# Bulk loads of an eight-core transformer kernel cut into pieces and issued by one engine

## The chip, the cores and the metric

The kernel runs on one Trainium2 chip, on all eight NeuronCores (die 0: cores 0 to 3, die 1: cores 4 to 7). Every core runs the same program. The metric is the device time of the slowest core, in microseconds; lower is better. A core has five engines with instruction streams of their own: TensorE (PE), VectorE (DVE), ScalarE (ACT), GpSimd (POOL) and SyncE (SP), and 16 DMA engines that serve what SP, ACT and POOL issue.

## What is computed

Two layers over 4096 tokens of width 128 (32 sequences of 128), each a gated cross-attention to a context of 77 rows of width 64 and then a gated feed-forward stage. Layer 0's is a mixture of eight experts (top 2), layer 1's a product-key memory whose queries are normalised over all tokens.

```python
x = x + tanh(g_xattn[0]) * attention0(layernorm(x), ctx)            # 16 heads of 8
x = x + tanh(g_ffn[0])   * experts(layernorm(x), W_router, W1, W2)  # 8 experts of 512, top 2
x = x + tanh(g_xattn[1]) * attention1(layernorm(x), ctx)
x = x + tanh(g_ffn[1])   * product_keys(layernorm(x), w_q, keys, down_embed, up_embed)
```

## The kernel before

Each core holds all 32 token tiles of 128 tokens in SBUF (X) and computes both attentions and the expert stage for all of them; only the last stage is for the core's own four tiles. The inputs are rotated so that a core's own tiles are tiles 0 to 3. No core waits for another.

An attention layer is a software pipeline over the 32 tiles. Step t of PE: the first half of the scores of tile t+1 (line 908), the transposed probabilities of t, the value products of t+1 (888 and 889, read ctxT), `pre` of t+2 (a transpose, 877, and the context product, 879, which waits for the context of t+2), the rest of the scores, `query` (898) and the weighted values (941, 947). ACT copies PSUM results (691, 693, 703, 713, 743) and takes the exponentials (721); DVE does the maxima, the shift and the normalisation, POOL the masks of the keys (539) and the powers for the layer norms. In layer 0 routing runs along: DVE's `route_apply` fills a ring of 12 rows XR, SP stores them to x_rows in HBM, and POOL sends token numbers to id_rows by indirect DMA (570). In layer 1 POOL fetches two expert outputs per tile (550), and DVE's `combine` adds them to X three tiles ahead. Between the layers lie the end of routing and 71 blocks of 128 rows of the expert stage (`turn_x` 1084, `hidden` 1095, `outs` 1106).

The order of all of it is written out by hand per engine, with semaphores. Contexts have two buffers ctxT0 and ctxT1 of 58 KB: SP's `ctx_load` (433) of tile t waits for the value products of tile t-2 (`v_proj`), and `pre` of tile t reads it one step later.

Who loads what:

- SP at the start: tokens of tiles 0 to 3 (423), ident and wk0 (425), context 0, bqk0, wq0, wv0, bv0 (439), context 1, wo0 (442), the first expert matrix w1 in one DMA of 2 MB (443), and the write of the id table (445). Then, per tile, a context and, in layer 0, a row store (456); between the layers the 71 stores of expert outputs (449).
- ACT at the start: hmask and rmask (673); after it has waited for all eight first-stage loads (`first_loaded`), five small loads (gates, cst, wr, br, bo, line 678), and only then its first activation (table load and copy, line 691). After tile 0's query copy the tokens of tiles 4 to 31 in one DMA of 1.8 MB in pieces of 512 bytes (750). In steps 0, 1 and 2 of layer 0 three, three and one of `moe_loads` (767): wq1, wk1, wv1; wo1, b1T, b2 (512 KB); w2, the second expert matrix, 2 MB. In steps 0, 1 and 2 of layer 1 likewise `peer_loads`: wqp and wqT (1 MB each), keysT (256 KB); gam, bet, downT (512 KB); up (512 KB). The memory of these lies over that of the expert stage, so ACT first waits for `combined`.

Readers: DVE waits for `x_loaded1` at step 1 (before the statistics of tile 4), for `w1_loaded` and `moe_loaded` before the expert stage, for `peer_loaded` in step 28 of layer 1; PE for `moe_loaded` before the expert stage and `peer_loaded` after the last attention tile. POOL waits for `small_loaded` after the masks of tiles 0 and 1.

## Time and profile before

| | us |
|---|---|
| runs of the kernel | 803.48, 818.56, 811.82 |
| median | 811.82 |
| profiled execution: span of the slowest core (6) | 802.7 |
| profiled execution: spans of all cores | 771.4 to 802.7 |

The profile is of one execution. The span is from the first to the last instruction of the core; the record holds no other time for that execution, so what lies around the span in a run can only be set against the three runs. Times in the rows count from the start of the span. L888 is line 888 of the kernel before; PEld is the weight load of PE; "q" (ACTq, SPq) marks an engine's queue of DMA issues; an arrow in brackets names what ended the idle time ahead of an instruction. A matmul on 32-bit data stands in the rows as two.

### The profile page before, as it was taken

What the parts mean: (1) busy time and instruction counts of PE and PEld (TensorE: products, weight loads), DVE (VectorE), ACT (ScalarE), POOL (GpSimd) and SP (SyncE); (2) the same over time, 40 slices, a digit from 0 to 9 for tenths busy, and PEclk for the clock granted to TensorE, in tenths of its full rate; (3) what the DMA queues carried; (4) which work ended last, traced back from release to release, by engine and by line L of the source; (5) the groups of instructions that cost most, each with busy time, mean ns of one, the idle gap of its engine ahead of it and who ended that gap; (6) DMA issues with size and microseconds to landing.
All of it is one profiled execution on the core that took longest, in us unless ns stands there. A gap on an engine that the chain in (4) does not pass through costs nothing.

```text
span 802.7 us, 21005 instructions; the slowest of 8 cores (771.4 to 802.7 us)
## 1 busy us (share of the span) xinstructions
PE 683.1 (85%) x6600; PEld 582.9 (73%) x6600; DVE 559.5 (70%) x2040; ACT 433.2 (54%) x1178; POOL 410.2 (51%) x666
## 2 busy tenths in 40 slices
PE   3889999999986169999994799999998998928988
PEld 2768777777765059999993577777777777706978
DVE  1767888888784456666663678888788887389862
ACT  2767777777763024444441577777677766111131
POOL 4333566666664655555533466677667653301521
PEclk9999999999997579999998899999999999855575
DMA  7520000000000012232261411111111100000000
GB/s 192 141 89 21 20 15 21 21 21 21 21 12 8 20 44 73 69 73 71 71 54 44 172 53 27 31 27 27 28 27 30 28 20 2 1 0 1 1 8 7
DMA packets 32449, 32.31 MB, mean 40 GB/s; under 512 B 8550, under 2 KB 28263, under 8 KB 31831
## 3 DMA queue, kind: packets, MB, share of 16 engines
q1 hardware_dynamic: 22194, 13.71, 6.7%
q0 software_dynamic: 6368, 8.89, 5.7%
q10 hardware_dynamic: 3781, 8.38, 3.3%
q8 instruction: 56, 0.92, 0.5%
q14 instruction: 50, 0.41, 0.2%
HBM read 23.78 MB, written 7.18 MB: 39 GB/s over the span
## 4 chain that ended last, share of the span: by engine, by line
PE 60%; DVE 14%; ACT 8%; issue 8%; DMA 5%; another core or an unknown queue 2%; POOL 1%; ACTq 1%; SPq 0%; DVEq 0%; POOLq 0%
PE S L908 13%; PE S L1095 8%; PE B L1106 8%; ACT G L713 6%; PE PT L925 5%; PE B L879 3%; PE B L1218 3%; PE PT L1218 3%; DVE E L1344 3%; PE B L888 2%; DMA ctxT<-in_ctxT 2%; PE PT L922 2%; PE B L889 2%; DVE mx L1333 2%
## 5 line engine op out<-in xcount | busy, mean ns | idle before, releaser
L908 PE MATMUL S<-Kbd,G 128*128 128x308 f32 x512 | 166.5, 450 | 19.9 <-ACT G L713 17.2
L908 PEld LDWEIGHTS S<-Kbd,G 128*128 128x128 f32 x512 | 90.9, 197 | 46.3 <-ACT G L713 23.0
L713 ACT ACTIVATE G<-B,bqk 32x128 f32<-32x128 f32 x256 | 91.8, 359 | 57.6 <-PE B L898 52.3
L743 ACT ACTIVATE PTs<-PT 128x512 f32<-128x512 f32 (+1 forms) x192 | 94.6, 524 | 27.7 <-PE PT L925 25.2
L1344 DVE TENSOR_TENSOR E<-S,mx 128x512 f32<-128x512 f32 (+1 forms) x256 | 108.3, 464 | 0.2
L1333 DVE TENSOR_REDUCE mx<-S 128x8 f32<-128x616 f32 x128 | 99.8, 780 | 11.6 <-PE S L908 11.5
L580 POOL DMA_INDIRECT Xg<-x_rows,order x71 | 72.3, 1018 | 66.1 <-PE PT L1084 55.3
L539 POOL TENSOR_TENSOR Kbd<-KT,hmask 128x308 f32<-128x308 f32 x64 | 45.0, 704 | 94.8 <-ACT KT L693 93.9
L721 ACT ACTIVATE E<-E 128x616 f32<-128x616 f32 x128 | 85.1, 710 | 4.2 <-DVE E L1344 2.7
L947 PE MATMUL B<-Vbd,PTs 128*64 128x18 f32 x2048 | 80.5, 211 | 1.8 <-issue 1.8
L550 POOL DMA_INDIRECT YG<-y_rows,slot_i x64 | 63.0, 985 | 32.2 <-DMA y_rows<-ysb 16.5
L947 PEld LDWEIGHTS B<-Vbd,PTs 128*64 128x64 f32 x2048 | 71.2, 138 | 10.5 <-issue 3.1
L925 PE MATMUL PT<-ident,E 128*128 128x128 f32 x512 | 78.7, 277 | 0.1
L1095 PE MATMUL S<-XT,w_now 128*128 128x128 f32 x568 | 76.6, 279 | 0.9 <-ACT XT L793 0.8
L1106 PE MATMUL B<-w,HT 128*128 x568 | 75.3, 276 | 1.2 <-issue 1.1
L570 POOL DMA_INDIRECT id_rows<-ids,row_u x64 | 64.0, 1000 | 16.6 <-issue 16.6
L925 PEld LDWEIGHTS PT<-ident,E 128*128 128x128 f32 x512 | 62.0, 143 | 13.5 <-ACT E L721 6.3
L1095 PEld LDWEIGHTS S<-XT,w_now 128*128 128x128 f32 x568 | 70.2, 195 | 2.1 <-DVE w_now L1689 1.2
L1106 PEld LDWEIGHTS B<-w,HT 128*128 128x128 f32 x568 | 69.1, 192 | 1.6 <-issue 1.5
L1696 DVE TENSOR_SCALAR HT<-S,b1T 128x128 f32<-128x128 f32 x142 | 43.3, 345 | 32.3 <-issue 19.0
L801 ACT ACTIVATE HT<-S,b1T 128x128 f32<-128x128 f32 x142 | 44.4, 363 | 34.5 <-issue 25.2
L1353 DVE TENSOR_TENSOR Vbd<-B,rmask 104x128 f32<-104x128 f32 x64 | 18.6, 291 | 49.7 <-ACT Vbd L703 36.2
(231 smaller groups left out, 1348.8 us busy)
## 6 DMA issues: line engine op xcount, KB each, us to landing
y_rows<-ysb SPq DMA_DIRECT2D x71, 64.0 KB
ctxT<-in_ctxT SPq DMA_DIRECT2D x64, 58.0 KB
w<-in_w SPq DMA_DIRECT2D x1, 2048.0 KB, 11.3
w<-in_w ACTq DMA_DIRECT2D x1, 2048.0 KB, 11.0
x_rows<-shared SPq DMA_DIRECT2D x32, 64.0 KB, 2.0
Xg<-x_rows,order POOLq DMA_INDIRECT x71
id_rows<-ids,row_u POOLq DMA_INDIRECT x64
YG<-y_rows,slot_i POOLq DMA_INDIRECT x64
```

Of the source, the lines that this page charges most:

```text
L570: nc.gpsimd.indirect_dma_start(out=id_rows, out_offset=bass.IndirectOffsetOnAxis(ap=row_u[:, c, t:t + 1], axis=0), in_=ids[:, t:t + 1], in ...
L580: nc.gpsimd.indirect_dma_start(out=Xg[b % NX][:], out_offset=None, in_=x_rows, in_offset=bass.IndirectOffsetOnAxis(ap=order[:, b:b + 1], a ...
L713: cp = nc.scalar.activation(QZ[tile.par][rows, q, :], B6[rows, 0:P], ACT.Identity, bias=bqk[l][rows, 0:1])
L721: nc.scalar.activation(e, e, ACT.Exp, scale=SCALE).then_inc(s["e_ready"], 1)
L743: nc.scalar.activation(PTs[q][0:rows, 0:blocks, :], PTB[b][0:rows, 0:blocks * P].rearrange("p (h n) -> p h n", h=blocks), ACT.Copy).then_i ...
L908: mm = nc.tensor.matmul(SB[b][:, q % 2, 0:QH * LK], QZ[tile.par][:, q, :], Kbd[tile.par][:].rearrange("p h k -> p (h k)"), start=True, sto ...
L925: tr = nc.tensor.transpose(bank[:, P * j:P * j + P], e[:, q // 2, P * j:P * j + P], ident[:])
L947: mm = nc.tensor.matmul(B7[m:m + TOKM, cols], pT[:, j, m:m + TOKM], Vmain[tile.par][:, cols], start=(q == 0 and j == 0), stop=(q == 2 and ...
L1095: mm = nc.tensor.matmul([S0, S1][f // 2][:, b % 2, P * (f % 2):P * (f % 2) + P], w1_now[b % 2][:, P * f:P * f + P], XT[b % 2][:], start=Tr ...
L1106: mm = nc.tensor.matmul([B6, B7][b % 2][:, 0:D], HT[b % 2][:, f, :], w2[:].rearrange("p e f d -> p (e f d)")[:, bass.ds(e * DFF + f * D, D ...
L1333: nc.vector.tensor_reduce(m.rearrange("p (q h) -> p q h", q=2), sc, AX.X, ALU.max).then_inc(s["smax_ready"], 1)
L1344: sub = nc.vector.tensor_tensor(e, sc[:, :, :, k0:k1], mq[:, :, :, None].to_broadcast([P, 2, QH, k1 - k0]), ALU.subtract)
```

## The change

All loads named above go to SP, except wq1, wk1, wv1, wo1, b1T and b2, which ACT still issues, two in each of steps 0 to 2 of layer 0.

- The five small loads stand on SP behind context 1 with wo0; between them stands the first piece of the remaining tokens. ACT goes from its wait for `first_loaded` to its first activation.
- The tokens of tiles 4 to 31 are seven pieces of four tiles (256 KB); the pieces after the first are issued behind the contexts of tiles 2, 6, 10, 14, 18 and 22, with two semaphores in turn. DVE waits at steps 1, 5, 9, ... for the piece of the next four tiles.
- The expert matrices are loaded expert by expert: w1's part and w2's part (256 KB each) behind the contexts of tiles 8, 10, ..., 22.
- The last stage's weights are 15 loads (wqp and wqT in quarters of 256 KB, downT and up in halves of 256 KB, keysT, gam, bet whole), one behind the context of each tile 2 to 16 of layer 1, after a wait of SP for `combined`.

```diff
@@ -71,6 +71,9 @@
 POOL_PARTS = 4
+
+XCHUNKS = TILES // CT - 1
+W_AT, PEER_AT, N_PEER = 8, 2, 15
 PSCALE = float(2 ** 14)
@@ -367,7 +370,7 @@
         s = {n: sem(n) for n in (
-            "x_loaded0 x_loaded1 first_loaded small_loaded moe_loaded peer_loaded ctx_loaded0 ctx_loaded1 w1_loaded "
+            "x_loaded0 x_loaded1 x_loaded2 first_loaded small_loaded moe_loaded peer_loaded ctx_loaded0 ctx_loaded1 w1_loaded w2_loaded "
             "consts_set bo_scaled bo_added iota_set wva_set tanh_set "
             "stats_ready statsp_ready mv_ready mvp_ready veps_ready vepsp_ready rstd_ready rstdp_ready xn_ready x_updated "
@@ -425,6 +428,24 @@
                 sp.dma_start(dst, src).then_inc(s["first_loaded"], 16)
             sp.wait_ge(s["wva_set"], 1)
+            def x_load(k):
+
+                t0 = CT * (k + 1)
+                sp.dma_start(X[:, t0:t0 + CT, :], xd[:, t0:t0 + CT, :]).then_inc(s[f"x_loaded{1 + k % 2}"], 16)
+
+            def expert_load(e):
+
+                f = slice(DFF * e, DFF * e + DFF)
+                sp.dma_start(w1[:, f], dram["w1"][:, f]).then_inc(s["w1_loaded"], 16)
+                sp.dma_start(w2[:, e], dram["w2"][:, e]).then_inc(s["w2_loaded"], 16)
+
+            quarters = [slice(PH // 4 * n, PH // 4 * (n + 1)) for n in range(4)]
+            halves = [slice(EHI // 2 * n, EHI // 2 * (n + 1)) for n in range(2)]
+            peer_loads = [(keysT[:], dram["keysT"]), (gam[:], dram["gam"]), (bet[:], dram["bet"]),
+                          *((wqp[:, n], dram["wqp"][:, n]) for n in quarters), *((wqT[:, n], dram["wqT"][:, n]) for n in quarters),
+                          *((downT[:, n], dram["downT"][:, n]) for n in halves), *((up[:, n], dram["up"][:, n]) for n in halves)]
+            assert len(peer_loads) == N_PEER
+
             for l in range(LAYERS):
                 def ctx_load(tile):
@@ -439,8 +460,11 @@
                 if l == 0:
-                    sp.dma_start(wo[0][:], dram["wo0"]).then_inc(s["small_loaded"], 16)
-                    sp.dma_start(w1[:], dram["w1"]).then_inc(s["w1_loaded"], 16)
+                    for dst, src in [(gates[:], dram["gates"]), (wo[0][:], dram["wo0"]), (bo[:], dram["bo"])]:
+                        sp.dma_start(dst, src).then_inc(s["small_loaded"], 16)
+                    x_load(0)
+                    for dst, src in [(cst[:], dram["cst"]), (wr[:], dram["wr"]), (br[:], dram["br"])]:
+                        sp.dma_start(dst, src).then_inc(s["small_loaded"], 16)
                     sp.wait_ge(s["zeros_set"], 1)
...
                 if l == 1:
@@ -450,6 +474,14 @@
                         ctx_load(Tile(t // 2, t % 2))
+                    if l == 0 and t % CT == 2 and 1 <= (t + 2) // CT < XCHUNKS:
+                        x_load((t + 2) // CT)
+                    if l == 0 and t >= W_AT and (t - W_AT) % 2 == 0 and (t - W_AT) // 2 < EXPERTS:
+                        expert_load((t - W_AT) // 2)
+                    if l == 1 and t == PEER_AT:
+                        sp.wait_ge(s["combined"], 1)
+                    if l == 1 and 0 <= t - PEER_AT < N_PEER:
+                        sp.dma_start(*peer_loads[t - PEER_AT]).then_inc(s["peer_loaded"], 16)
                     if l == 0 and t >= STORE_LAG:
...
                         sp.wait_ge(s["xr_ready"], k + 1)
@@ -464,7 +496,7 @@
         N_FIRST, N_SMALL = 8, 6
-        N_MOE, N_PEER = 7, 7
+        N_MOE = 6
         @block.gpsimd
         def _(pool):
@@ -673,14 +705,9 @@
             act.wait_ge(s["first_loaded"], 16 * N_FIRST)
-            for dst, src in [(gates[:], dram["gates"]), (cst[:], dram["cst"]), (wr[:], dram["wr"]), (br[:], dram["br"]),
-                             (bo[:], dram["bo"])]:
-                act.dma_start(dst, src).then_inc(s["small_loaded"], 16)
             act.wait_ge(s["consts_set"], 1)
             moe_loads = [(wq[1][:], dram["wq1"]), (wk[1][:], dram["wk1"]), (wva[1][0:DC, :], dram["wv1"]), (wo[1][:], dram["wo1"]),
-                         (b1T[:], dram["b1T"]), (b2[:], dram["b2"]), (w2[:], dram["w2"])]
-            peer_loads = [(wqp[:], dram["wqp"]), (wqT[:], dram["wqT"]), (keysT[:], dram["keysT"]), (gam[:], dram["gam"]),
-                          (bet[:], dram["bet"]), (downT[:], dram["downT"]), (up[:], dram["up"])]
+                         (b1T[:], dram["b1T"]), (b2[:], dram["b2"])]
             for l in range(LAYERS):
                 def xk_evac(tile, l=l):
@@ -746,9 +773,6 @@
                 xk_evac(Tile(0, 0))
                 q_evac(Tile(0, 0))
-                if l == 0:
-                    act.dma_start(X[:, 4:TILES, :], dram["x"].rearrange("(t p) d -> p t d", p=P)[:, 4:TILES, :])\
-                        .then_inc(s["x_loaded1"], 16)
                 xk_evac(Tile(0, 1))
...
                 q_evac(Tile(0, 1))
@@ -761,10 +785,8 @@
                             nc.scalar.activation(tg[:], gates[:], ACT.Tanh).then_inc(s["tanh_set"], 1)
-                        if tile.t == 0 and l == 1:
-                            act.wait_ge(s["combined"], 1)
-                        for dst, src in (moe_loads, peer_loads)[l][3 * tile.t:3 * tile.t + 3]:
-                            act.dma_start(dst, src).then_inc(s[("moe_loaded", "peer_loaded")[l]], 16)
+                        for dst, src in moe_loads[2 * tile.t:2 * tile.t + 2] if l == 0 else ():
+                            act.dma_start(dst, src).then_inc(s["moe_loaded"], 16)
                     pt_evac(tile, 0)
...
                         ot_evac(tile + -1)
@@ -1109,6 +1131,7 @@
                         mm.then_inc(s["y_done"], 1)
                     pe.wait_ge(s["moe_loaded"], 16 * N_MOE)
+                    pe.wait_ge(s["w2_loaded"], 16 * EXPERTS)
                     pe.wait_ge(s["eb_ready"], 1)
                     expert = {}
@@ -1419,8 +1442,9 @@
                     if has(tile + 3):
-                        if at == 1 and l == 0:
-                            dve.wait_ge(s["x_loaded1"], 16)
+                        if at % CT == 1 and l == 0:
+                            k = at // CT
+                            dve.wait_ge(s[f"x_loaded{1 + k % 2}"], 16 * (k // 2 + 1))
                         ln_stats(tile + 3, l)
...
                         slot_cast(c)
@@ -1707,7 +1731,7 @@
                     expert = {}
-                    dve.wait_ge(s["w1_loaded"], 16)
+                    dve.wait_ge(s["w1_loaded"], 16 * EXPERTS)
                     w1_copy(0)
...
                     for b in range(BLOCKS):
```

## Rows read from the trace of the kernel before

**Rows 1.** Cores: span from first to last instruction, mean granted TensorE clock

```profile
core 0: 777.2 us, clock 0.910
core 1: 771.7 us, clock 0.912
core 4: 802.3 us, clock 0.910
core 5: 801.5 us, clock 0.908
core 6: 802.7 us, clock 0.908
core 7: 800.1 us, clock 0.915
```

**Rows 2.** Page part 2, core 6, 40 slices of 20 us: DMA tenths, GB/s

```profile
DMA  7520000000000012232261411111111100000000
GB/s 192 141 89 21 20 15 21 21 21 21 21 12 8 20 44 73 69 73 71 71 54 44 172 53 27 31 27 27 28 27 30 28 20 2 1 0 1 1 8 7
```

**Rows 3.** Line L888 in layer 1, core 2, then core 6 (ns min/median/max, first, last start)

```profile
L888 PE MATMUL B<-wva,ctxT x64: 273/275/582, 426.5 to 641.1; 65*128 65x128 f32 x64
...
L888 PE MATMUL B<-wva,ctxT x64: 272/275/583, 442.4 to 671.9; 65*128 65x128 f32 x64
```

**Rows 4.** Timeline of core 6 (start, duration in us), start of the kernel

```profile
6.93 0.36 ACTq L678 DMA_DIRECT2D gates<-in_gates  x1
7.32 0.71 PE L879 MATMUL B<-ctxT,wk 64*128 64x77 f32 x2
10.73 1.28 ACT L691 ACT_TABLE_LOAD   x1 [10.73 <-issue]
12.03 0.28 ACT L691 ACTIVATE xnT<-B 128x128 f32<-128x128 f32 x1
```

**Rows 5.** Timelines of cores 5, 7 and 4; line L888 of core 4

```profile
9.76 1.28 ACT L691 ACT_TABLE_LOAD   x1 [9.76 <-issue]
...
9.80 1.28 ACT L691 ACT_TABLE_LOAD   x1 [9.80 <-issue]
...
23.47 2.39 PE L908 MATMUL S<-Kbd,G 128*128 128x308 f32 x4 [1.61 <-issue]
...
L888 PE MATMUL B<-wva,ctxT x6: 273/418/582, 15.0 to 35.7; 65*128 65x128 f32 x6
```

**Rows 6.** Chain of cores 6 and 0; timeline and line L888 of core 6

```profile
38.14 9.01 DMA ctxT<-in_ctxT
...
37.93 9.40 DMA ctxT<-in_ctxT
...
47.19 0.44 PE L879 MATMUL B<-ctxT,wk 64*128 64x77 f32 x2 [2.02 <-DMA ctxT<-in_ctxT]
48.94 2.26 PE L908 MATMUL S<-Kbd,G 128*128 128x308 f32 x4
...
L888 PE MATMUL B<-wva,ctxT x4: 273/275/356, 37.5 to 44.6; 65*128 65x128 f32 x4
...
L888 PE MATMUL B<-wva,ctxT x4: 275/316/357, 44.4 to 55.3; 65*128 65x128 f32 x4
```

**Rows 7.** DMA issues: count, KB each, us to landing

```profile
w<-in_w SPq DMA_DIRECT2D x1, 2048.0 KB, 11.3
x_rows<-shared SPq DMA_DIRECT2D x32, 64.0 KB, 2.0
```

**Rows 8.** Waits of SP's queue, core 6, 60 to 240 us (total, times, longest)

```profile
SPq L433 <- PE B L889: 140.2, 24, 6.4
```

**Rows 9.** Layer 1's first tiles on core 6: timeline, line L888

```profile
460.48 0.44 PE L879 MATMUL B<-ctxT,wk 64*128 64x77 f32 x2 [0.97 <-DMA ctxT<-in_ctxT]
...
L888 PE MATMUL B<-wva,ctxT x4: 273/274/275, 451.6 to 458.9; 65*128 65x128 f32 x4
...
L888 PE MATMUL B<-wva,ctxT x4: 273/274/275, 458.8 to 468.2; 65*128 65x128 f32 x4
```

## The prediction

> **What bounds the kernel now.** I read the views in this order. First the spans of the cores [rows 1]: the time is that of the slowest core, and all four cores of die 1 (800.1 to 802.7 us) end some 28 us behind those of die 0, at nearly the same mean granted clock (0.908 on core 6, 0.912 on core 1). Then the page's slices [rows 2]: the DMA engines are busy at 7, 5 and 2 tenths in the first three slices and near 0 or 1 for the rest of layer 0, and a second burst of 172 GB/s stands in slice 23. So loads can matter in two places only: the first 60 us, and the start of layer 1's attention. Between the first and the last value product (L888) of layer 1 lie 214.6 us on core 2 and 229.5 on core 6 [rows 3]: the slow die loses half of its 28 us there, spread over tiles, in a place that no load marks. I treat that as a property of the execution, not of this change, and come back to it as a rival.
>
> At the start PE has finished tile 0's first products at 8.03, but ACT, which must take them out of PSUM, first issues five small DMAs, from 6.93 on, and on core 6 only then begins its table load (10.73, 1.28 us) and the first copy (12.03) [rows 4]. PE, POOL and DVE all wait for it. On cores 5 and 7 the same issues are done earlier: the table load starts at 9.76 and 9.80 [rows 5].
>
> Then the bulk: behind the 2 MB second expert matrix that ACT issues in its third step, a context that SP issued at 38.14 lands 9.01 us later, and its product waits 2.02 us, until 47.19; the four score products after it then take 2.26 us [rows 6]. That is the lower of the two clock levels (1.2 GHz) after the idle time; core 4's first ones took 2.39, also at the lower level [rows 5].
>
> **The change, part by part.**
>
> *Small loads off ACT.* Removed from ACT ahead of its first copy: 5 issues, 6.93 to 10.73, 3.8 us. The copy can then start neither before the product it reads (8.03) nor before 6.93 + 1.28 = 8.21; so near 8.25 instead of 12.03 [rows 4]: 3.8 us on core 6, and by the table loads' starts 2.8 on core 5 and 2.9 on core 7 [rows 4, 5]. Everything after hangs on this copy, so I count all of it; the table load itself stays. The five go to SP behind the second context, with the output weights and one 256 KB piece of tokens: seven issues, then the write of the id table. At ACT's pace (five in 3.8 us) these eight take 6.1 us. They hold back what is behind them on SP, the third context, which waits for PE's first value product anyway (15.0 on core 4 [rows 5], some 11.2 then): SP, which now begins the last of its first-stage issues before ACT's 6.93, is free near 12, so the third context may go out 1 us after that product; its reader comes only a tile later, so 0, at worst 1 us. The last small load now stands behind 2 MB of expert weights; then some 0.6 MB stand ahead of it, and at the 186 GB/s of the expert matrix (2048 KB in 11.3 us) [rows 7] that is 3.4 us. Its first reader on the path is POOL, behind the mask product of tile 1; a wait of POOL there would delay tile 2's mask, and I expect it shorter than now.
>
> *Tokens.* One issue of ACT, in its queue beside running activations, becomes seven pieces on SP, at the second to 22nd tile; each is issued several tiles before VectorE's statistics read it. The new wait on DVE has behind it the layer norm of three tiles ahead; with that lead it costs 0. If a piece were late, the price would be a landing (at 186 GB/s 1.4 us for 256 KB, beside the 2.0 that 64 KB take [rows 7]).
>
> *Expert matrices.* 4 MB that now move in two bursts become eight times two pieces of 256 KB, one pair every second tile from tile 8 to 22. First gain: no burst in front of a context. On core 6 the tile with the wait takes 10.9 us by L888 (44.4 to 55.3) against 7.1 for the one before (37.5 to 44.6) [rows 6]: 3.8, the 2.02 of idle time and 1.8 from the lower clock behind it. First cost: SP issues two more DMAs per second tile, 1.5 us at ACT's pace; from 60 to 240 us it waits for PE's value product 24 times, 5.8 us each [rows 8], so 0 us. The pieces' first use is after routing, past the end of the layer's tiles. 512 KB at 186 GB/s are 2.8 us of a tile's 7: the next context, issued one tile later, finds the queue empty. Bounds: 0 from the idle engines (0 to 1 tenths in slices 4 to 12 [rows 2]), and 3.8 per tile if each pair did to a context what the burst did; I take 0, since the burst was eight to sixteen times as large.
>
> *Last-stage weights.* In layer 1 ACT issues seven before the PSUM copies of its first three steps, beside running exponentials, and there PE, not ACT, is late; their removal gives 0, at most the 3.8 us that five issues cost in a row at the start. The burst held a context on core 6 by 0.97 us, and that tile took 9.4 us against 7.3: 2.1 [rows 9]. Fifteen issues move to SP at one per tile from tile 2 to 16, 256 KB each at most; the first reader is DVE in step 28. The wait for the first combined tile is already met when SP comes to it, since the context issued just before needs a later product. Remaining ACT issues in layer 0 (six instead of seven, over three tiles): 0.
>
> The Trainium skill ("DMA: Bandwidth & Descriptors", Rules for kernel authors; Anatomy of one DMA) speaks against the change: it wants DMAs of at least 1 MiB and puts a fixed cost of about 2 us on each. The trace agrees on the size of that cost (2.0 us to landing for 64 KB [rows 7]). If that cost of the two pieces of a pair did not overlap, the pair would hold the queue for 6.8 us instead of 2.8, nearly the tile's 7, and the blocked case below would come near; the sum by overlap stays as it is.
>
> **Sum on the profiled execution (span 802.7 us).** Core 6: 3.8 + 3.8 + 2.1 = 9.7, to 793.0. Core 4, which was no earlier at the table load than core 6: 3.8, to 798.5. Core 7: 2.9, to 797.2. Core 5: 2.8, to 798.7. The slowest is then core 5, and the gain 4.0 us; it would be 9.7 if the slowest core stayed the one with the waits. Core 4 also lost time at the start, but not to a DMA: its scores stayed at the lower clock level longer [rows 5]. That I leave in. In executions whose slowest core carries waits the gain is nearer to the upper figure, so I take 5.0. The record has no separate time for the profiled execution; its span is 9.1 us under the median of the three runs shown (811.8) and 0.8 under their lowest, and I subtract from the median: 811.8 - 5.0 = 806.8 us.
>
> **Rivals.**
>
> *Absorbed.* Something that the change doesn't touch eats the earlier start. For it: core 6 carries 9.7 us more of waits and start than the sum leaves it, core 5 only 2.8, and yet they end 1.2 us apart [rows 1], so on this die most of a delay is made good later; and the late clock of core 4 can fall on any core. Gain 0 to 2, time 810.8. Against it: on die 0 cores 0 and 1 end 5.5 us apart [rows 1], and core 0 is the one with a 9 us context landing at tile 5 as on core 6 [rows 6], so there a shift is kept. Chance 0.17.
>
> *The pieces block the contexts.* All bulk now stands in SP's own queue ahead of the next context. If a context landed as late as the 9.0 us of tile 5, each of the 8 tiles with a pair would cost 3.8 us: 30 - 5, time 837. It decides when 570 KB need more than a tile's 7 us, below 81 GB/s per core; the expert matrix got 186 and slice 1 had 192 with all cores loading [rows 2, 7]. Chance 0.05, slower by 3%.
>
> The Trainium skill ("DMA: Bandwidth & Descriptors", Queues, rings and completion order) says that each DMA engine takes turns between the rings of different issuers, packet by packet, so a context on SP's ring would share with ACT's bulk, and stand fully behind SP's own. The trace does not bear the first half out: the context landed after 9.01 us behind ACT's matrix [rows 6].
>
> *Die 1 takes die 0's course.* Its tiles in layer 1 cost 229.5/31 = 7.4 us, those of core 2 6.9 [rows 3], from the same instructions. If the two courses depend on how engines fall into step, another start may land die 1 in the quicker one: slowest core near 777.2 - 3.8 - 3.8, some 770; time 770 + 9 = 779, faster by 4%. Against: all four cores of a die lie close together, whatever waits each had, which speaks for the die. Chance 0.10.
>
> *The change does nothing for ACT's start*, for instance because first_loaded comes later with more on SP. All those issues stand behind the last first-stage weight in SP's order, so 0.02, with the absorbed case.
>
> **Numbers.** Forecast (gain 3 to 10) 0.66; absorbed or nothing 0.19; blocked 0.05; other course 0.10. A measurement of this kernel tells about 2%, 16 us, from no change (its three runs spread over 15 us). The forecast and the absorbed case lie within that. Faster 0.12 (the other course and 0.02 of the forecast), same 0.83, slower 0.05. Range: the forecast's own is 801 to 810; with the spread of a median of such runs (5 us each way) and the absorbed case 793 to 815. It leaves out the two far cases, 0.15.
>
> **What would show it.** ACT's table load at about 7 us and its first copy near 8.3, no idle time of PE put down to a context on any core, L888 intervals of 7 us for tiles 4 to 6, DMA slices of 1 to 2 tenths from tile 8 to 22 in place of 7 and 5 at the start, no 172 GB/s slice, and w_now's first copy unchanged against the end of routing. The forecast is wrong if the first copy is later than 9, if contexts are waited for in tiles 9 to 24, or if the tile time of layer 1 changes on die 1.

## The result: 3.9 us faster, and the profile after

The changed kernel takes 802.42 us in the median of 19 runs (798.80 to 817.77), the kernel before 805.64 in the median of 19. The ratio is 0.9952, 95% interval 0.993 to 0.9975: 3.9 us (1 - 0.9952, times 805.6), a small gain, far below 2%, that 19 runs on each side do tell from none. The forecast was a gain of 5.0 us, 806.8 from the 811.8 of the three runs shown ahead of it. Executions in which one die ran disturbed are left out of all ratios here, but not of the medians, which is why the two medians differ by 3.2 us and not 3.9, and the profile of e7_experts_mb is of such a one.

The spans of the cores come first again (core, span, clock), as in [rows 1]:

```profile
core 0: 789.1 us, clock 0.911
core 3: 798.1 us, clock 0.910
core 6: 770.1 us, clock 0.911
core 7: 766.3 us, clock 0.915
```

The gap between the dies is still there, 24 us between their medians, but the dies have changed places: die 0 now ends last. Core 6, the slowest before, is 32.6 us quicker and core 0 11.9 us slower. Which die is late turns out below to go with the chip and not with the kernel, so these two profiles seem to come from different chips, and comparing a core with itself tells nothing here. I compare slowest with slowest (802.7 and 798.1: 4.6 us) and means over all eight cores.

The slices of the page, 20 us each (DMA busy in tenths, then GB/s), against [rows 2]:

```profile
DMA  3212143220100023232261121221101100000000
GB/s 83 52 50 70 42 86 60 53 54 16 20 16 11 13 57 72 71 73 69 69 58 36 44 66 54 69 65 41 29 23 30 28 17 2 1 0 1 1 7 7
```

The 192 and 141 GB/s of the first two slices are spread at 42 to 86 over the first nine, and the 172 of slice 23 has become 41 to 69 over six. The timeline of core 0 at the start (start, duration, in us), against [rows 4]:

```profile
5.65 0.59 SPq L464 DMA_DIRECT2D gates<-in_gates  x1
...
7.36 0.71 PE L901 MATMUL B<-ctxT,wk 64*128 64x77 f32 x2
...
8.17 1.28 ACT L718 ACT_TABLE_LOAD   x1 [8.17 <-PE B L901]
...
9.20 0.43 SPq L469 DMA_DIRECT2D id_rows<-id_table  x1
9.46 0.28 ACT L718 ACTIVATE xnT<-B 128x128 f32<-128x128 f32 x1
```

The five issues are gone from ACT and SP is through all of them at 9.63. But the table load does not run beside the product: the bracket says that it sat idle until PE's product, ended at 8.07, and only then began. The first copy starts at 9.46 here and between 9.00 and 10.30 on the eight cores.

No core has an idle time of PE that a context ended. Line L910 (L888 before) over tile 5 on core 3 (ns min, median, max; first and last start):

```profile
L910 PE MATMUL B<-wva,ctxT x4: 275/316/356, 41.8 to 48.9; 65*128 65x128 f32 x4
```

That tile takes 7.0 us (7.1 with the second of the two products), where core 6 took 10.9 [rows 6]. The intervals of tiles 2 to 8 are 6.4 to 7.1 us on all eight cores.

The best ruler for all kernels here is the first start of that value product in a tile, as a mean over the eight cores. Each row comes from a single profile, so differences of 1 us between two rows, above all in layer 1, prove little. The ratios of the experiments are to runs of the kernel before on the same chip. "Start" is tile 0 of layer 0, "end 0" tile 31 of layer 0, and "start 1" and "end 1" the same two of layer 1:

```
                     start  end 0  start 1  end 1   median us   ratio to before (95%)
before                14.5  239.0   434.9   656.9
changed               12.4  234.5   429.7   651.2   802.42   0.9952 (0.9930-0.9975)
e1_small_only         12.1  240.3   435.5   658.3   808.44   1.0017 (0.9988-1.0046)
e2_pieces_only        13.5  236.9   432.5   654.3   802.92   0.9978 (0.9949-1.0006)
e3_peer_burst         12.4  235.7   431.2   654.4   804.17   0.9979 (0.9950-1.0009)
e4_experts_at_once    12.2  242.1   437.8   659.2   810.91   1.0045 (1.0010-1.0080)
e5_table_early        11.2  233.1   429.0   650.7   803.82   0.9948 (0.9911-0.9984)
e6_experts_act        12.3  240.2   436.6   658.9   808.22   1.0025 (0.9985-1.0064)
e7_experts_mb         12.2  235.8   434.4   656.2   802.71   0.9965 (0.9925-1.0005)
e8_tokens_at_once     12.3  235.0   429.2   650.7   801.22   0.9932 (0.9895-0.9969)
e9_w2_pieces          14.3  236.5   432.7   656.5   804.50   0.9979 (0.9961-0.9997)
e10_few_fetches       12.3  235.0   432.0   646.8   786.28   0.9735 (0.9686-0.9783)
e11_experts_2mb       12.4  234.8   429.6   651.7   802.54   0.9971 (0.9931-1.0011)
e12_direct_fetches    12.1  235.1   431.6   646.2   785.56   0.9742 (0.9701-0.9783)
```

The changed kernel gains 2.1 us by the first value product, 4.5 by the end of layer 0, 5.2 by the start of layer 1 and 5.7 at its end. For its own 19 runs the record names no chip; e7, e8 and e11, which differ from it only in how a part of the bulk is cut and issued, give 0.9932 to 0.9971 against the kernel before on their own chip, so the gain does not rest on a pair of chips. One thing moves these means by chance: on a core whose clock rises late the first two intervals are 11.6 and 9.1 us in place of 9.7 and 6.4, some 4.6 us, or 0.6 in the mean. Core 4 before had it (its first row at full clock starts at 33.0 us, core 5's at 21.5), none of the changed kernel's; two cores of e2_pieces_only and one each of e3, e6, e7, e8 and e11 had it.

### The profile page after: what moved, and what is told of

Its sections match the earlier page's. It is cut to its first block, busy times and chain, and to the rows that moved or that the text cites. A ratio compares the mean times of both kernels' runs of the same rounds, so it can differ in the third digit from the quotient of the medians.

```text
span 798.1 us, 21032 instructions; the slowest of 8 cores (766.3 to 798.1 us)
## 1 busy us (share of the span) xinstructions
PE 681.6 (85%) x6600; PEld 582.3 (73%) x6600; DVE 557.8 (70%) x2040; ACT 434.1 (54%) x1177; POOL 410.5 (51%) x666
## 4 chain that ended last, share of the span: by engine, by line
PE 61%; DVE 16%; issue 8%; ACT 8%; another core or an unknown queue 3%; DMA 2%; POOL 1%; SPq 0%; DVEq 0%; ACTq 0%; POOLq 0%
PE S L930 12%; PE S L1117 8%; PE B L1128 8%; ACT G L740 5%; PE PT L947 5%; DVE E L1367 3%; PE B L901 3%; PE B L1241 3%; PE PT L1241 3%; PE B L910 2%; DVE mx L1356 2%; PE B L911 2%; PE PT L944 2%; PE B L977 2%
## 5 line engine op out<-in xcount | busy, mean ns | idle before, releaser
L930 PE MATMUL S<-Kbd,G 128*128 128x308 f32 x512 | 164.8, 446 | 19.8 <-ACT G L740 16.8
L969 PEld LDWEIGHTS B<-Vbd,PTs 128*64 128x64 f32 x2048 | 71.4, 137 | 11.6 <-issue 4.3
L823 ACT ACTIVATE HT<-S,b1T 128x128 f32<-128x128 f32 x142 | 44.5, 364 | 34.7 <-issue 24.8
L815 ACT ACTIVATE XT<-PT 128x128 f32<-128x128 f32 x71 | 19.7, 277 | 61.0 <-PE PT L1106 60.7
```

The source lines that it names most:

```text
L930: mm = nc.tensor.matmul(SB[b][:, q % 2, 0:QH * LK], QZ[tile.par][:, q, :], Kbd[tile.par][:].rearrange("p h k -> p (h k)"), start=True, sto ...
L969: mm = nc.tensor.matmul(B7[m:m + TOKM, cols], pT[:, j, m:m + TOKM], Vmain[tile.par][:, cols], start=(q == 0 and j == 0), stop=(q == 2 and ...
```

## The experiments

### Which part pays, and when

**e1_small_only.** The kernel before, the five small loads moved alone:

```diff
-            for dst, src in [(gates[:], dram["gates"]), (cst[:], dram["cst"]), (wr[:], dram["wr"]), (br[:], dram["br"]),
-                             (bo[:], dram["bo"])]:
-                act.dma_start(dst, src).then_inc(s["small_loaded"], 16)
...
+                    for dst, src in [(gates[:], dram["gates"]), (wo[0][:], dram["wo0"]), (bo[:], dram["bo"]), (cst[:], dram["cst"]),
+                                     (wr[:], dram["wr"]), (br[:], dram["br"])]:
+                        sp.dma_start(dst, src).then_inc(s["small_loaded"], 16)
                     sp.dma_start(w1[:], dram["w1"]).then_inc(s["w1_loaded"], 16)
```

> The kernel before with one edit: the five small loads go from ScalarE to SyncE, behind wo0 and ahead of the 2 MB w1; all bulk loads stay as they were. Theory (the earlier start and the removed context waits both count): the first copy of ScalarE starts at 9.5 us as in the changed kernel (12.03 on core 6 before), the context waits of tile 5 and of layer 1 stay (up to 2 us of idle TensorE on some cores, a tile of 10 us instead of 7), ratio to before 0.997 (0.995 to 0.999). Rival 1 (the start is absorbed later and only the waits count): same first copy, ratio 1.000. Rival 2 (the start is everything): ratio 0.995, as the whole change.

The start is there (12.1 against 14.5), and by the end of layer 0 the kernel is 1.3 us behind the one before. The ratio, 1.0017, is above the theory's 0.995 to 0.999; it is rival 1's, but the start is lost at once, in tile 2, and not later. Line L887 (that same product) and the timeline of PE on core 7; then ACT's first issue of that step, here and on core 7 of the kernel before:

```profile
L887 PE MATMUL B<-wva,ctxT x2: 273/274/275, 34.7 to 34.8; 65*128 65x128 f32 x2
```

```profile
21.31 0.39 PE L887 MATMUL B<-wva,ctxT 65*128 65x128 f32 x2
...
23.45 0.44 PE L878 MATMUL B<-ctxT,wk 64*128 64x77 f32 x2 [1.42 <-DMA ctxT<-in_ctxT]
...
25.79 1.11 PE L924 MATMUL PT<-ident,E 128*128 128x128 f32 x4 [1.54 <-ACT PTs L742]
26.69 2.26 PE L907 MATMUL S<-Kbd,G 128*128 128x308 f32 x4
31.62 2.42 PE L907 MATMUL S<-Kbd,G 128*128 128x308 f32 x4
```

```profile
19.72 4.17 ACTq L766 DMA_DIRECT2D wq<-in_wq  x1
...
22.25 0.34 ACTq L767 DMA_DIRECT2D wq<-in_wq  x1
```

PE reaches the product of the third context before that context has landed behind the 2 MB first matrix, and waits 1.42 us. Then it waits 1.54 us more, for a PSUM copy of ACT. ACT is late because its own issue of wq1, ahead of that copy, took 4.17 us where the same issue took 0.34 before. This second wait is the more regular one: on all eight cores the issue takes 2.98 to 4.17 us and PE waits 1.46 to 1.73 us for ACT, while a context is waited for on seven, 0.25 to 1.82 us. The issue ends at 22.9 to 24.1 us on all cores, and in the kernel before it began only at 22.2 to 23.2. So it seems to be held by something that clears then. That this is the bulk ahead of it (DMA engines 0.95 busy from 17 to 23 us on core 7) is argued, not shown, but without the matrix it goes through at once (e8_tokens_at_once).

After the waits the granted clock falls to its lower level (1.2 GHz) on six cores, for 3.4 to 10.2 us; on core 7 (mean 0.57 from 23 to 35 us) that gives score groups of 2.26 and 2.42 us in place of 1.20 to 1.30, and the interval from 21.3 to 34.7 is 13.3 us where it is 6.4 undisturbed. On the other cores it is 9.1 to 12.8. Before, PE came some 2.5 us later to the same place, and the waits were 0.4 us at most. So the 2.5 us were converted into two waits and a low clock. The small loads alone are worth nothing while the matrix stands where it stands.

**e2_pieces_only.** The changed kernel, the five small loads back on ACT:

```diff
             act.wait_ge(s["first_loaded"], 16 * N_FIRST)
+            for dst, src in [(gates[:], dram["gates"]), (cst[:], dram["cst"]), (wr[:], dram["wr"]), (br[:], dram["br"]),
+                             (bo[:], dram["bo"])]:
+                act.dma_start(dst, src).then_inc(s["small_loaded"], 16)
```

> The changed kernel with one part undone: gates, cst, wr, br and bo are again issued by ScalarE ahead of its first activation; all bulk stays in pieces. Theory (both count): first copy at 11 to 12 us, no TensorE idle time put down to a context on any core, ratio to before 0.998 (0.996 to 1.000). Rival 1 (only the waits count): ratio 0.995. Rival 2 (the start is everything): 1.000.

End 0 is 236.9: 2.1 of the 4.5 us are there without the early start. No context is waited for. The first copies start at 10.17 to 11.27 (before: 11.06 to 12.05): with less under way the same five issues are done sooner, on core 6 in 2.4 us in place of 3.8. So with the bulk in pieces the small loads' own share of the start is only 1.1 us. The other 2.4 us at end 0 are this early start (1.1) and the two late clocks (1.2 in the mean).

**e9_w2_pieces.** The kernel before, only the second matrix in pieces:

```diff
-                         (b1T[:], dram["b1T"]), (b2[:], dram["b2"]), (w2[:], dram["w2"])]
+                         (b1T[:], dram["b1T"]), (b2[:], dram["b2"])]
...
                         ctx_load(Tile(t // 2, t % 2))
+                    if l == 0 and t >= 8 and t % 2 == 0 and (t - 8) // 2 < EXPERTS:
+                        e = (t - 8) // 2
+                        sp.dma_start(w2[:, e], dram["w2"][:, e]).then_inc(s["w2_loaded"], 16)
```

> The kernel before with one part of the change: the second expert matrix (2 MB) in 8 pieces of 256 KB, one by the sync engine behind the context of every second tile from 8 on, and not whole by ScalarE at its step of tile 2. Small loads, tokens, first matrix and last-stage weights as before. Theory (that matrix on ScalarE's queue is what delayed the context of tile 5): no interval of tile 5 over 7.2 us on any core (before: 10.8, 7.6, 10.2 and 10.7 us on cores 0, 1, 3 and 6, 7.0 to 7.2 on the others), no context waited for in tiles 4 to 6, first copies still after 11.5 us, and the time under the kernel before by 0 to 3 us (ratio 0.996 to 1.0, as the slowest core is not always one that lost there). Rival (the context of tile 5 waits for its own buffer or for all that was loaded since the start): intervals of 8 us and more at tile 5 stay on two or more cores.

The same line over tile 5 on core 3, before and then here (10.3 us and 7.1, with the second of the two products):

```profile
L888 PE MATMUL B<-wva,ctxT x4: 275/316/356, 44.8 to 55.1; 65*128 65x128 f32 x4
```

```profile
L891 PE MATMUL B<-wva,ctxT x4: 275/316/356, 44.3 to 51.4; 65*128 65x128 f32 x4
```

All eight cores have 7.0 or 6.9 there, and end 0 is 2.5 us earlier, 1.9 without the late clock of core 4. This one move is about half of the gain there, and by the ratio (0.9979 against 0.9952) about half of the time too; the theory holds. At end 1 only 0.4 us are left in this one profile. The burst of layer 1, untouched here, still made cores 4 to 7 wait for a context, 0.5 to 2.6 us.

**e3_peer_burst.** The changed kernel, the seven last-stage loads back on ACT:

```diff
+                        if tile.t == 0 and l == 1:
+                            act.wait_ge(s["combined"], 1)
+                        for dst, src in peer_loads[3 * tile.t:3 * tile.t + 3] if l == 1 else ():
+                            act.dma_start(dst, src).then_inc(s["peer_loaded"], 16)
```

> The changed kernel with the last-stage weights as before: seven loads of 4.3 MB issued by ScalarE in the first three steps of layer 1. Theory: a slice of some 170 GB/s comes back near 430 to 450 us, some core waits 1 to 2 us for a context in layer 1's tiles 2 to 4 and shows one tile of 9 us; by the slowest core this is worth 0.5 to 2 us, ratio to before 0.9965 (0.995 to 0.998). Rival (that burst is hidden anyway, as it was on all cores but one of the profiled execution): 0.995, as the whole change.

On core 3 the context of that stretch is late again:

```profile
446.58 0.71 PE L897 MATMUL B<-ctxT,wk 64*128 64x77 f32 x2 [2.85 <-DMA ctxT<-in_ctxT]
```

The slice of 174 GB/s is back, and the interval is 12.2 us where the others have 6.6. But this happened on one core (core 2 waited 0.2 us), on the die that ends first, so the time hardly shows it (0.9979 against 0.9952, intervals that overlap). What the burst costs the slowest core is a matter of which core it hits; core 6 before was one [rows 9].

**e8_tokens_at_once.** The changed kernel, the tokens whole on ACT as before (256 KB pieces on SP taken out):

```diff
                 q_evac(Tile(0, 0))
+                if l == 0:
+                    act.dma_start(X[:, 4:TILES, :], dram["x"].rearrange("(t p) d -> p t d", p=P)[:, 4:TILES, :])\
+                        .then_inc(s["x_loaded1"], 16)
```

> The changed kernel with the tokens of tiles 4 and up loaded in one piece by ScalarE behind its first tile's work, as in the kernel before, and not in pieces of 256 KB by the sync engine; small loads, expert matrices and last-stage weights as in the changed kernel. In the experiment with only the small loads moved, the interval of tile 2 was 9.1 to 13.4 us on every core and contexts were waited for 1.4 to 3.9 us. Theory A (that wait came from the 2 MB matrix ahead of the third context in the sync engine's queue): here nothing large is ahead of it, so the interval of tile 2 stays at 6.4 to 7.5 us, no context is waited for, and the time is 802 to 803. Theory B (it came from all bytes under way, the tokens among them): the interval of tile 2 or 3 is 8 to 11 us and contexts are waited for 1 to 3 us, and the time is 804 to 806.

No wait for a context, the interval of tile 2 at 6.4 us on seven cores, and on core 2 9.1 behind an 11.6 of the late clock. ACT's issue of wq1, at 19.7 to 21.1 us, as early as in e1_small_only, takes 0.36 us. The time is 801.22. So the waits of e1_small_only need the matrix, and the tokens alone don't make them: cutting up the tokens is worth nothing by itself.

### How much may stand in front of a context

**e4_experts_at_once.** The changed kernel, all 16 pieces (4 MB) in one go:

```diff
-                    if l == 0 and t >= W_AT and (t - W_AT) % 2 == 0 and (t - W_AT) // 2 < EXPERTS:
-                        expert_load((t - W_AT) // 2)
+                    if l == 0 and t == W_AT:
+                        for e in range(EXPERTS):
+                            expert_load(e)
```

> The changed kernel with all 16 expert pieces (4 MB) issued together behind the context of tile 8, on SyncE. Theory (contexts are safe only because the pieces in front are small): at 186 GB/s the 4 MB hold the queue 22 us, the context of tile 9 is issued some 7 us later and is needed 7 us after that, so TensorE idles some 8 us there on every core, then runs some matmuls at the lower clock level: 8 to 12 us worse than the changed kernel, ratio to before 1.005 to 1.010. Rival (the order of the queue hardly matters, since the transfers of all rings share the engines anyway): wait under 2 us, ratio 0.995 to 0.997.

PE waited 4.9 to 7.0 us on every core, and the interval was 13.7 to 16.3 us. Core 3, SP's queue first:

```profile
56.40 0.47 SPq L454 DMA_DIRECT2D ctxT<-in_ctxT  x1
...
64.99 2.09 SPq L440 DMA_DIRECT2D w<-in_w  x1
67.12 0.67 SPq L439 DMA_DIRECT2D w<-in_w  x1
...
69.25 0.75 SPq L454 DMA_DIRECT2D ctxT<-in_ctxT  x1
```

```profile
ctxT<-in_ctxT SPq DMA_DIRECT2D x1, 58.0 KB, 6.9
```

```profile
76.18 0.70 PE L902 MATMUL B<-ctxT,wk 64*128 64x77 f32 x2 [5.66 <-DMA ctxT<-in_ctxT]
```

Issues cost time here: from 56.9 on, SP needs 12.3 us for 16 pieces and a store, one of them 2.09, and issues the context at 69.25 where its turn was near 63.4, one tile behind the one at 56.40. It then lands after 6.9 us. The price has two parts, a late issue (5.9) and a late landing (4.8 over the usual 2.1).

**e7_experts_mb** and **e11_experts_2mb** put 1 MB behind every fourth context and 2 MB behind the contexts of tiles 8 and 16:

```diff
+                    if l == 0 and t >= W_AT and (t - W_AT) % 4 == 0 and (t - W_AT) // 2 < EXPERTS:
+                        expert_load((t - W_AT) // 2)
+                        expert_load((t - W_AT) // 2 + 1)
...
+                    if l == 0 and t >= W_AT and (t - W_AT) % 8 == 0 and (t - W_AT) // 2 < EXPERTS:
+                        for e in range((t - W_AT) // 2, (t - W_AT) // 2 + 4):
+                            expert_load(e)
```

> The changed kernel with two pairs of expert pieces (1 MB) behind the contexts of tiles 8, 12, 16 and 20, in place of one pair (512 KB) behind those of every second tile. 1 MB at the 220 to 330 GB/s which a burst of these pieces moved is 3.2 to 4.8 us, below the tile time of 7.0 us. Theory (a step's bytes are hidden as long as they move within the time of a tile): no context is waited for, intervals stay at 6.6 to 7.5 us, time as the changed kernel, 802.4. Rival (the spacing of a pair per two tiles is what protects them): waits for a context of 1 to 3 us at tiles 9, 13, 17 and 21, 3 to 8 us in sum, and 805 to 810.

> The changed kernel with four pairs of expert pieces (2 MB) behind the contexts of tiles 8 and 16. One pair per two tiles and two pairs per four tiles (1 MB) left no wait; all eight pairs at once (4 MB) cost 4.9 to 7.0 us of wait. At 220 to 330 GB/s 2 MB take 6.4 to 9.5 us. Theory (a context has about 10 us between its issue and its use, less its own landing of 2 us; what stands ahead of it in the queue beyond some 8 us is waited for, and 4 MB at 13 to 19 us are 5 to 11 beyond): a wait of 0 to 1.5 us at tiles 9 and 17, intervals there 7.0 to 8.5, and the time 802 to 804. Rival (the slack is shorter, as the wait of 2.02 us behind one 2 MB matrix in the kernel before suggests): waits of 2 to 4 us each, intervals of 9 to 12 us, and the time 806 to 812.

With 1 MB no context is waited for; with 2 MB one is, on one core, for 0.2 us. The context behind 2 MB on core 6:

```profile
ctxT<-in_ctxT SPq DMA_DIRECT2D x1, 58.0 KB, 6.1
```

Both rivals fall, and both times are the changed kernel's (802.71 and 802.54). The landings give one number for the slack. A context was waited for 2.02 us when it landed after 9.01 [rows 6]; for 2.80 when it landed after 9.8 (next experiment); for 5.66 when it came 5.9 late and landed after 6.9; and not at all at 6.1, nor at 6.97 behind the second 2 MB on core 7. The differences are 6.99, 7.0 and 7.1: a context may land up to 7.0 us behind its turn, one tile's time, and each us beyond is waited for. The theory of e11 had its time right, but not this slack, which it put at 10 us.

**e6_experts_act.** The changed kernel, the two matrices whole, on ACT's queue:

```diff
+                    if l == 0 and tile.t == W_AT - 1:
+                        act.dma_start(w1[:], dram["w1"]).then_inc(s["w1_loaded"], 16)
+                        act.dma_start(w2[:], dram["w2"]).then_inc(s["w2_loaded"], 16)
```

> The changed kernel with the two expert matrices loaded whole (2 MB each), issued by ScalarE in its step of tile 7, and not in 16 pieces by the sync engine. The experiment with all 16 pieces on the sync engine behind the context of tile 8 had a wait of 4.9 to 7.0 us for a context on every core and an interval of 13.7 to 16.3 us. Theory A (a context waits for what stands ahead of it in its own issuer's queue; the engines take turns between the queues of different issuers, as the Trainium skill, DMA: Bandwidth & Descriptors, section Queues, rings and completion order, has it): the contexts get through beside the matrices, land within 3 to 5 us, TensorE waits for none or under 1 us, all intervals stay under 9 us and the time is 802 to 804. Theory B (the bytes ahead count whatever their issuer): the context behind them lands after 9 us or more as in the kernel before (9.01 us behind a matrix of ScalarE's), TensorE waits 3 to 7 us for it, and the time is 807 to 811.

Core 3, the context that SP issued at 70.55, 2 us behind ACT's issues, and PE's wait for it:

```profile
ctxT<-in_ctxT SPq DMA_DIRECT2D x1, 58.0 KB, 9.8
```

```profile
80.38 0.44 PE L896 MATMUL B<-ctxT,wk 64*128 64x77 f32 x2 [2.80 <-DMA ctxT<-in_ctxT]
```

It took 9.8 us, the next one 9.1, and PE waited 1.9 to 4.1 us on all cores. Theory A wanted 3 to 5 us and falls: the turns between issuers on which it rests do not show in these landings, and another issuer does not shield a context of 58 KB from 4 MB. The wait is smaller than in e4_experts_at_once (4.9 to 7.0) because the context's issue is not held back: two issues in place of 16. The Trainium skill ("DMA: Bandwidth & Descriptors", Issuing engines are not separate DMA queues) says that DMAs of all engines run on the same DMA engines and interleave, and that another issuer saves only the time of issuing; these rows agree with that.

### The table load

**e5_table_early.** The changed kernel with one more activation:

```diff
             act.wait_ge(s["wva_set"], 1)
-            act.wait_ge(s["first_loaded"], 16 * N_FIRST)
             act.wait_ge(s["consts_set"], 1)
+            nc.scalar.activation(warm[:], lneps[:, 0:1], ACT.Copy)
+            act.wait_ge(s["first_loaded"], 16 * N_FIRST)
```

> The changed kernel, with one added activation (a copy of a set 128x1 column to a new one) ahead of ScalarE's wait for the first loads. In the changed kernel the table load of 1.28 us starts at 8.17 us, when the first product of TensorE is there (8.07), and the first copy runs at 9.46. Theory (the load of the table was the last thing that the first copy waited for, and the product now is): the table load stands ahead of 7 us, the first copy starts at about 8.2 us, 1.3 us earlier on every core, and the time is 1.3 us under that of the changed kernel (802.4, so some 801; ratio to the kernel before 0.993 to 0.995). Rival (the start is slack, because TensorE, VectorE and the contexts come next): the first copy is 1.3 us earlier but the first interval between the score groups of tiles 0 and 1 grows by as much, or the third context is waited for, and the time stays at 802.4.

Core 6:

```profile
4.42 1.28 ACT L709 ACT_TABLE_LOAD   x1 [4.42 <-POOLq L523]
...
5.71 0.20 ACT L709 ACTIVATE warm<-lneps 128x1 f32<-128x1 f32 x1
...
7.78 0.71 PE L903 MATMUL B<-ctxT,wk 64*128 64x77 f32 x2
8.58 0.28 ACT L720 ACTIVATE xnT<-B 128x128 f32<-128x128 f32 x1 [2.66 <-PE B L903]
```

The copy now stands directly behind the product, on the eight cores at 7.74 to 8.61. The means move by 1.1 us at the start and 1.4 at the end of layer 0, and only 0.6 and 0.5 are left in layer 1, which is within their scatter. The ratio, 0.9948, stands against 0.9952 for the changed kernel: the mechanism is shown, but its 1.3 us (0.16%) are not resolved in the time, and I don't call this kernel faster than the changed one. The Trainium skill ("ScalarE: Activation LUTs", Step-by-step: what each stage is for) has the compiler put the load right before the first activation that needs it; the trace agrees, since the load follows that activation across the wait.

### Why one die ends 25 us late

On the chip of e1 to e4, die 1 ended last in all 35 runs of the kernel before and in all 12 of e1_small_only; on the chip of e9 to e11, die 0 did in all 19 of the kernel before and all 10 of e9_w2_pieces. The variants of the changed kernel agree: die 1 was last in all 36 runs of e2, e3 and e4, die 0 in all 14 of e10 and e11. So it goes with the chip, and neither kernel changes it. The gap sits in the tiles for which GpSimd works through indirect DMAs; in the last two tiles of layer 1, with no fetch left, the late die takes 6.6 to 6.7 us as the other.

**e10_few_fetches** leaves the fetches of expert rows out from tile 6 of layer 1 on; **e12_direct_fetches** moves the same bytes by SP, from fixed rows, so other values are combined:

```diff
-                        if tile.t + NF - 1 < TILES:
+                        if tile.t + NF - 1 < NF:
                             fetch(tile.t + NF - 1)
...
+                    k = t - 2 + NF
+                    if l == 1 and t >= 2 and k < TILES:
+                        sp.wait_ge(s["combined"], k + 1 - NF)
+                        for c in range(2):
+                            r = P * (c * TILES + k)
+                            sp.dma_start(YG[k % NF][:, c, :], y_rows[r:r + P, :]).then_inc(s[f"x_stored{k % NF}"], 16)
```

> The changed kernel without the fetches of the expert rows (2 indirect DMAs per tile on GpSimd) of tiles 6 and up in layer 1: the combination of these tiles uses the rows that the first six tiles fetched. In every program of this study the cores of one die need 7.2 to 7.4 us per tile of layer 1 and those of the other 6.6, at one granted clock; in the last tiles, for which nothing is fetched any more, both need 6.6 to 6.7. Theory (the fetches, or GpSimd's work for them, make the difference): both dies at 6.4 to 6.7 us per tile, spans of the two dies within 8 us of each other, and the time under the changed kernel by 15 to 20 us (some 782 to 787). Rival (the difference comes from elsewhere, as from the semaphores or the memory of that die): one die still at 7.2 to 7.4 us, time 800 to 803.

> The changed kernel with the fetches of tiles 6 and up in layer 1 made by the sync engine, as two plain DMAs of 64 KB per tile from fixed rows, and not by GpSimd as indirect ones: the combination gets other expert rows, but the same bytes move from the same memory. With these fetches left out the time was 786.3 us and layer 1 ran at 6.6 us per tile on all eight cores, where one die of the changed kernel needs 7.2 to 7.4. Theory (it is the indirect DMAs as GpSimd issues them that cost one die 0.6 to 0.8 us per tile): all cores stay at 6.6 to 6.7 us per tile and the time is 785 to 789. Rival (the bytes that arrive in the core's memory, or their read from the shared rows, slow that die): one die again at 7.1 to 7.4 us per tile, 799 to 803.

The value product's line over layer 1: the changed kernel on cores 3 and 7; then, each on a core of its late die, e10_few_fetches (core 1) and e12_direct_fetches (core 6):

```profile
L910 PE MATMUL B<-wva,ctxT x64: 273/275/579, 436.7 to 666.8; 65*128 65x128 f32 x64
...
L910 PE MATMUL B<-wva,ctxT x64: 273/275/582, 422.4 to 636.8; 65*128 65x128 f32 x64
```

```profile
L910 PE MATMUL B<-wva,ctxT x64: 273/275/582, 441.4 to 657.0; 65*128 65x128 f32 x64
```

```profile
L916 PE MATMUL B<-wva,ctxT x64: 273/275/583, 438.6 to 653.4; 65*128 65x128 f32 x64
```

230.1 and 214.4 us for the two dies of the changed kernel, then 215.6 and 214.8 on the late die: without GpSimd's indirect DMAs the difference within layer 1 is gone, with the bytes still moved as well as without them, and some 17 us of the time with it (ratios 0.9735 and 0.9742 against 0.9952). The median interval there is 6.6 us on all eight cores of both. Three things are left open. The theory of e10 also wanted the dies within 8 us of each other, and their medians are still 14.6 us apart in e10 and 12.5 in e12. And e12 changed two things at once, the issuer and, as its rows are fixed, the scattered reads into reads of one piece, so which of the two matters is not shown. Nor is it shown whether it is the transfer or the work of GpSimd for it.

The number of indirect DMAs per tile is the same on both dies, and so is the time of one on GpSimd: 0.99 us on core 3 and 0.99 on core 7. What is different is this wait, on core 3 of the changed kernel from 520 to 620 us:

```profile
DVE rden L1384 <- remote: 9.0, 10, 1.7
```

Cores 0 to 2 have 7.0 to 8.4 us of it, cores 4 to 7 none in that stretch, nor has any core of the two experiments; core 6 of the kernel before had 7.5 us. The instruction waits for the signals of PE's weighted values, so "remote" here is a signal for which the profile shows no late work, and I read it as one that arrives late while GpSimd's indirect DMAs are under way. That reading is argued, not shown; why it is so on one die only stays open, and so does the rest of the gap, some 10 us up to the start of layer 1, where indirect DMAs of layer 0 and of the expert stage were not touched.

## Why the prediction held, and where it did not

The number held: 3.9 us measured, 5.0 forecast, in the case given 0.66. It held narrowly: the interval is 2.0 to 5.6 us, the case began at 3, and the absolute 806.8 is 4.4 us off, because the three runs it started from lay 6.2 us above the median of the 19. By its own steps:

- **Small loads off ACT** was mis-sized, and the step that failed is named easily: "neither before the product (8.03) nor before 6.93 + 1.28", near 8.25. It let the table load run beside PE's product. It waits for the same things as the copy behind it, the product among them, so the price is 8.07 + 1.28, and the copy starts at 9.0 to 10.3. The term is 2.1 us in the mean, not 2.8 to 3.8. e5_table_early gets 1.1 us back at just that place. My own bound for "wrong", a first copy later than 9, was met. (So was another, a changed tile time of layer 1 on die 1: 7.4 us before, 6.9 after. That one the chips explain.)
- **The terms were added as if independent**, and that was wrong too. e1_small_only has the first one alone and gets nothing from it; with the pieces in place it is worth 1.1 us of start, and the pieces themselves are worth 1.0 there. I had weighed the first matrix's bytes in front of the small loads, and not in front of the third context or of ACT's next issues. The forecast of the whole change is spared by this, as the matrix is gone from that place in it.
- **Tokens 0:** confirmed by e8_tokens_at_once.
- **Expert matrices:** the 3.8 us of tile 5 on core 6 were right for that core, and on cores 0 and 3 it was 3.8 and 3.2, on the others 0 to 0.6: 1.5 us in the mean. e9_w2_pieces, one move, gives 2.5 at the end of layer 0, 0.6 of which is core 4's late clock. SP's issues at 0 held for pairs and for 1 and 2 MB; at 4 MB they cost 5.9 us. "The next context finds the queue empty" held with room: contexts of tiles 8 to 18 land after 2.1 to 2.9 us in the median of a core (of the five whose landings the trace has), with 7.0 allowed.
- **Last-stage weights:** layer 1 lasts 222.0 us in the mean before and 221.5 after (end 1 less start 1), so 0.5, where core 6 had 2.1. It hits one or two cores, mostly of the die with time to spare.
- **The sum** took core 5's 4.0 and leaned to 5.0 for executions with core 6 last. The slowest cores differ by 4.6 in the two profiles, but on different dies. That the forecast is close is in part luck: the start is over-priced by 1.3 us, and the 1.0 us above core 5's 4.0 was a guess at how often the slowest core carries waits, which no run here measures.
- **The rivals.** *Absorbed* (a gain of 0 to 2 us): fell, if by little, as the 4.5 us of layer 0 are still there at the end (5.7) and the time's interval begins at 2.0. *Pieces block the contexts*: fell, and its mechanism is real: at 4 MB it costs 7.6 us at the end of layer 0. The blocked case was never near: a pair's pieces land after 3.1 to 5.8 us each, longer than the 2.8 that I had for both, but within the 7 they have. *Die 1 takes die 0's course*: fell. The two profiles look like it, but on a given chip the same die is late with either kernel, as the prediction's first part had assumed. What the slow tiles of one die cost in layer 1, e10 and e12 show: some 17 us of time.

## What to carry over

Find how long a small transfer may take before its reader waits (here 7.0 us, one tile), and cut bulk loads so that what stands ahead of it, by any issuer, takes less; cutting finer than that buys nothing (512 KB, 1 MB and 2 MB a step gave the same time). Price a forward move together with the loads that it will now run into, since an earlier start alone only met the same load at its height, in a context that landed late and in an issue of ACT that took 4.17 us in place of 0.34. And an engine's table load hangs behind the same wait as its first activation; a throwaway activation ahead of the wait moves it out.

## What was not expected of the hardware

One die ended some 21 to 28 us behind the other in the profiles of both kernels and of most experiments, at the same granted clock (0.911 and 0.913 in the changed kernel), and which one it is goes with the chip (die 1 on three of those that the experiments ran on, die 0 on the fourth), not with the kernel. In layer 1 the cause is bound to GpSimd's indirect DMAs, shown by taking them away: 15 us per core of that die. And issues have a price of their own when much is under way: of 16 in a row on SP the second to seventh took 0.43 us each and a later one 2.09, and in e1_small_only a single issue of ACT took up to 4.17 us and held ACT's next PSUM copy.
